# Layer one of a three-layer feature-interaction network: all six full tiles in three rounded terms, the rest tile as squares, and the tail in two column tiles

## The edit

Tiles: `FINE` now holds all six tiles. ScalarE rounds each, VectorE makes four of the low parts, GpSimd two (tiles 2 and 5); high and low parts have two buffers each. From the third chunk on TensorE contracts each tile in three f32r matmuls. The rest: the products are grouped so that the twelve left over are squares; ScalarE squares the loaded fields straight into the rounded tile and, once more, the twelve rows that GpSimd takes the low part of, and VectorE's product of the rest is gone except in the first chunk. The first tile's product is made one chunk ahead (`DVE_AHEAD`), and the slot tables are set anew. The tail: the 39 matmuls of the last 64 rows alternate between output partitions 0 to 63 and 64 to 127; ScalarE copies the second half out, and VectorE adds it.

```diff
-DVE_PAIRS = {slot: (n - 1) % NZ for n, slot in enumerate((0, 5, 7, 10, 15, 17, 20))}
-PE_PAIRS = {slot + 8: t for slot, t in DVE_PAIRS.items() if t < NT}
-PE_PAIRS.update({19: 2, 29: 5, 30: NT})
-del PE_PAIRS[18], PE_PAIRS[28]
+DVE_AHEAD = (39, 36)
+DVE_PAIRS = {0: 1, 5: 2, 10: 3, 15: 4, 19: 5}
+PE_PAIRS = {7: 0, 11: 1, 16: 2, 20: 3, 25: 4, 29: 5, 30: NT}
 PE_G = 1
 PE_LAYER2 = {14 + n: range(5 * n, min(5 * n + 5, F)) for n in range(8)}
 DVE_FIRST = {7: ((1, 0), (1, 1), (1, 2)), 9: ((1, 3), (1, 4), (1, 5), (1, 6))}
 PE_FIRST = {8: ((1, 0), (1, 1), (1, 2)), 9: ((1, 3), (1, 4), (1, 5), (1, 6))}
 DVE_FIRST.update({11 + t: ((2, t),) for t in range(NZ)})
 PE_FIRST.update({12 + t: ((2, t),) for t in range(NZ)})
-DVE_FIRST.update({24 + n: ((3, (n - 1) % NZ),) for n in range(NZ)})
+DVE_FIRST.update({25 + t: ((3, t),) for t in range(NT)})
 PE_FIRST.update({27 + t: ((3, t),) for t in range(NZ)})
 ACT_REST = (27, 2)
-FINE = (2, 5)
-ACT_FINE = {12: 2, 22: 5}
-DVE_FINE = {14: 2, 24: 5}
+FINE = (0, 1, 2, 3, 4, 5)
+ACT_FINE = {0: 0, 4: 1, 9: 2, 14: 3, 19: 4, 22: 5}
+DVE_FINE = {2: 0, 7: 1, 17: 3, 22: 4}
+POOL_FINE = {1: 2, 2: 5}
 SPLIT_FIRST = {10: 1, 19: 2}
 ACT_O0 = 3 * NQ + 3
 DVE_O0 = 3 * NQ + 5
 ACT_Y2 = 22
-ACT_WEIGHTS = {0: (3,), 1: (4, 5), 2: (6,), 3: (7,), 4: (8, 9)}
-DVE_WEIGHTS = {2: 6, 5: 8}
+ACT_WEIGHTS = {0: (3,), 1: (4, 5, 6), 2: (7,), 3: (8, 9)}
+DVE_WEIGHTS = {2: 6, 5: 9}
...
-def last_fine(st, t):
+def fine_before(st, t):
 
     k = FINE.index(t)
-    return (st, FINE[k - 1]) if k else (st - 1, FINE[-1])
+    return (st, FINE[k - 2]) if k >= 2 else (st - 1, FINE[k - 2])
+
+
+def lowered(st, t):
+
+    own = [k for k in FINE if (k in POOL_FINE.values()) == (t in POOL_FINE.values())]
+    return (st - LEAD - 2) * len(own) + own.index(t) + 1
...
-        xb = sb("xb", [RK, 2, CH])
+        xb = sb("xb", [RK, CH])
         z = sb("z", [128, ZR, CH])
-        zb = sb("zb", [RK, CH])
-        zfh = sb("zfh", [128, CH], f32r)
-        zfl = sb("zfl", [128, CH], f32r)
+        zfh = sb("zfh", [128, 2, CH], f32r)
+        zfl = sb("zfl", [128, 2, CH], f32r)
...
-            for q in range(1, NW, 2):
+            for q in (1, 3, 5, 7, 8):
                 low_weights(pool, q)
 
             def low_rest(c, sums):
 
-                pool.wait_ge(zh_ready, c)
+                pool.wait_ge(zh_ready, 2 * c)
                 pool.wait_ge(pool_done, sums)
-                pool.tensor_tensor(zr[RL:RK, :], zb[RL:RK, :], zr[RL:RK, :].bitcast(f32), ALU.subtract)\
+                pool.tensor_tensor(zr[RL:RK, :], xb[RL:RK, :], zr[RL:RK, :].bitcast(f32), ALU.subtract)\
                     .then_inc(zr_ready, 1)
                 pool.wait_ge(zr_ready, c)
+
+            def low_pairs(st, t, sums):
+
+                n = fined(st, t)
+                pool.wait_ge(zfh_ready, n)
+                pool.wait_ge(pool_done, sums)
+                if n > 2:
+                    pool.wait_ge(z_used, used(*fine_before(st, t)))
+                pool.tensor_tensor(zfl[:, n % 2, :], z[:, (st * NT + t) % ZR, :], zfh[:, n % 2, :].bitcast(f32), ALU.subtract)\
+                    .then_inc(zfp_ready, 1)
+                pool.wait_ge(zfp_ready, lowered(st, t))
...
+                if 0 < b // BPC < NCH - 1 and b % BPC in POOL_FINE:
+                    low_pairs(LEAD + b // BPC + 1, POOL_FINE[b % BPC], n + 1)
...
             def high_rest(c):
 
                 st = LEAD + c
-                act.wait_ge(z_ready, made(st, NT))
+                act.wait_ge(xb_in, 16 * c)
                 act.wait_ge(z_used, used(st - 1, NT))
-                act.activation(zr[:, :], zb[:, :], ACT.Copy).then_inc(zh_ready, 1)
+                act.activation(zr[:, :], xb[:, :], ACT.Square).then_inc(zh_ready, 1)
+                act.wait_ge(zh_ready, 2 * c - 1)
+                act.activation(xb[RL:RK, :], xb[RL:RK, :], ACT.Square).then_inc(zh_ready, 1)
 
             def high_pairs(st, t):
 
+                n = fined(st, t)
                 act.wait_ge(z_ready, made(st, t))
-                if fined(st, t) > 1:
-                    act.wait_ge(z_used, used(*last_fine(st, t)))
-                act.activation(zfh[:, :], z[:, (st * NT + t) % ZR, :], ACT.Copy).then_inc(zfh_ready, 1)
+                if n > 2:
+                    act.wait_ge(z_used, used(*fine_before(st, t)))
+                act.activation(zfh[:, n % 2, :], z[:, (st * NT + t) % ZR, :], ACT.Copy).then_inc(zfh_ready, 1)
...
+            act.wait_ge(y2_summed, len(ENDS))
+            act.activation(y2e[:, :], y2_p[TAIL:2 * TAIL, 0:S], ACT.Copy).then_inc(odd_ready, 1)
...
                 if t == NT:
-                    p = RK if c else REST
-                    if c:
-                        dve.wait_ge(xb_in, 16 * c)
-                    if c == 1:
-                        dve.wait_ge(z_used, used(LEAD, NT))
-                    elif c:
-                        dve.wait_ge(zr_ready, c - 1)
-                    to, of = zb[0:p, a:e], [xb[0:p, k, a:e] for k in range(2)]
-                    if c == 0:
-                        to, of = to.rearrange("p (k s) -> p k s", s=S), [xb0[:, k, a // S:e // S, :] for k in range(2)]
-                    dve.tensor_tensor(to, of[0], of[1], ALU.mult).then_inc(z_ready, 1)
+                    dve.wait_ge(rest_in[st], 16)
+                    at = slice(a // S, e // S)
+                    dve.tensor_tensor(zb0[:, at, :], xb0[:, at, :], xb0[:, at, :], ALU.mult).then_inc(z_ready, 1)
                     return
...
-                        dve.wait_ge(zfl_ready, fined(*user))
+                        dve.wait_ge(zfp_ready if user[1] in POOL_FINE.values() else zfl_ready, lowered(*user))
...
+                    if slot == DVE_AHEAD[c > 0] and c + 2 < NCH:
+                        make_pairs(LEAD + c + 2, 0)
...
-                                     op0=ALU.mult, op1=ALU.add).then_inc(tail_ready, 1)
+                                     op0=ALU.mult, op1=ALU.add).then_inc(last_ready, 1)
+            dve.wait_ge(last_ready, 3)
+            dve.wait_ge(odd_ready, 1)
+            dve.tensor_tensor(y2t[:, :], y2t[:, :], y2e[:, :], ALU.add).then_inc(tail_ready, 1)
...
                 if fine(st, t):
-                    k = FINE.index(t)
-                    pe.wait_ge(zfl_ready, fined(st, t))
+                    k, n = FINE.index(t), fined(st, t) % 2
+                    pe.wait_ge(zfp_ready if t in POOL_FINE.values() else zfl_ready, lowered(st, t))
                     if fined(st, t) == 1:
                         pe.wait_ge(w0f_ready, len(FINE))
-                    pe.matmul(o0_p[:, a:e], w0fh[:, k, :], zfh[:, a:e], start=False, stop=False)
-                    pe.matmul(o0_p[:, a:e], w0fl[:, k, :], zfh[:, a:e], start=False, stop=False)
-                    pe.matmul(o0_p[:, a:e], w0fh[:, k, :], zfl[:, a:e], start=False, stop=False).then_inc(z_used, 1)
+                    if t == 0:
+                        pe.wait_ge(o0l_ready, st)
+                    pe.matmul(o0_p[:, a:e], w0fh[:, k, :], zfh[:, n, a:e], start=(t == 0), stop=False)
+                    pe.matmul(o0_p[:, a:e], w0fl[:, k, :], zfh[:, n, a:e], start=False, stop=False)
+                    pe.matmul(o0_p[:, a:e], w0fh[:, k, :], zfl[:, n, a:e], start=False, stop=False).then_inc(z_used, 1)
                     return
...
-                mm = pe.matmul(y2_p[0:TAIL, 0:S], gs[:, i, 0:TAIL], w2s[:, i, :], start=(i == 0), stop=(i == F - 1))
+                at = i % 2 * TAIL
+                mm = pe.matmul(y2_p[at:at + TAIL, 0:S], gs[:, i, 0:TAIL], w2s[:, i, :], start=(i < 2), stop=(i >= F - 2))
             mm.then_inc(y2_summed, 1)
...
-            first[F * k:F * k + F, t], second[F * k:F * k + F, t] = f, (f + REP * t + k) % F
+            first[F * k:F * k + F, t], second[F * k:F * k + F, t] = f, (f + REP * t + k + 1) % F
         g = t // 2 * EXTRA + np.arange(EXTRA)
-        first[R3:, t], second[R3:, t] = g, (g + REP * NT + t % 2) % F
+        apart = np.where(np.isin((g + SHIFTS) % F, np.arange(FORMS * EXTRA, F)), SHIFTS, 0)
+        first[R3:, t], second[R3:, t] = g, (g + (apart if t % 2 else REP * NT + 1)) % F
     g = np.arange(FORMS * EXTRA, F)
+    g = np.concatenate([g, (g - SHIFTS) % F])
     for at in (0, RH, RL):
-        first[at:at + REST, NT] = np.concatenate([g, g])
-        second[at:at + REST, NT] = np.concatenate([(g + REP * NT) % F, (g + REP * NT + 1) % F])
+        first[at:at + REST, NT] = second[at:at + REST, NT] = g
         held[at:at + REST, NT] = True
-    rest = np.zeros((RK, 2, N), np.float32)
-    for k, of in enumerate((first, second)):
-        rest[held[:RK, NT], k] = by_field[of[:RK, NT][held[:RK, NT]]]
+    rest = np.zeros((RK, N), np.float32)
+    rest[held[:RK, NT]] = by_field[first[:RK, NT][held[:RK, NT]]]
```

More of the change, by code:

```diff
@@ L87, in made @@
 def made(st, t):
-    return st * NZ + (t + 1 if st <= LEAD else (t + 1) % NZ + 1)
+    return min(st, LEAD + 1) * NZ + max(st - LEAD - 1, 0) * NT + t + 1
 def fine(st, t):
@@ L203, in cin_kernel @@
         y2t = sb("y2t", [TAIL, S])
```

(43 more changed lines are left out.)

## The computation

```python
# x: (1024, 39, 16); w0: (39*39, 128); w1, w2: (39*128, 128)
for idx in range(3):
    w = weights[idx].reshape(39, fk, 128)      # fk = 39, 128, 128
    out = einsum('bid,bjd,ijs->bsd', x0, xk, w) + biases[idx][None, :, None]
    outs.append(out); xk = out
return sum(concatenate(outs[1:], axis=1), axis=-1)
```

## The kernel as it stood

| what | value |
| --- | --- |
| time, median of 3 runs | 1205.28 us (1204.66 to 1206.19) |
| the profiled execution | 1203.93 us, span 1202.1 us, granted TensorE clock 0.997 |
| busy over the span | TensorE 98%, VectorE 88%, ScalarE 65%, GpSimd 79% |
| chain that ended last | TensorE 93%, VectorE 5% |
| VectorE product of two fields, 128x512 (`z`), 500 to 799 us | mean 1088 ns; 672 to 1390 ns in one chunk |
| VectorE product of the rest, 76x512 (`zb`) | mean 1386 ns |
| ScalarE high part, 128x512 (`zfh`) and 76x512 (`zr`) | mean 632 and 633 ns |
| GpSimd low part of the rest, 12x512 (`zr`) | mean 1283 ns |

### Profiler output for the unedited kernel

One profiled execution on the slowest core, in us unless ns is written; L12 is line 12 of the kernel. 1 busy time (PEld: TensorE's weight loads), 2 busy tenths in 40 slices (PEclk: granted clock), 3 DMA queues, 4 the chain that ended last, 5 costly groups with the idle time before them and its releaser, 6 DMA issues.

```text
span 1202.1 us, 20288 instructions
## 1 busy us (share of the span) xinstructions
PE 1177.0 (98%) x5041; PEld 922.7 (77%) x5041; DVE 1053.0 (88%) x3169; ACT 783.4 (65%) x2601; POOL 944.5 (79%) x967
## 2 busy tenths in 40 slices
PE   5999999999999999999999999999999999999997
PEld 4677878777777778777777777787777777777787
DVE  5899999999998399999999998399999999999284
ACT  4477777767676277777676776277676677777173
POOL 5588888888887288888888888288888898888274
PEclk9999999999999999999999999999999999999999
DMA  7532252333322222222233221222222332221000
GB/s 209 174 107 70 79 174 73 90 92 98 98 87 54 62 72 87 83 78 88 91 97 97 93 72 49 87 64 79 89 79 90 95 98 95 70 73 60 12 6 3
DMA packets 97825, 101.50 MB, mean 84 GB/s; under 512 B 42980, under 2 KB 56900, under 8 KB 97580
## 3 DMA queue, kind: packets, MB, share of 16 engines
q1 hardware_dynamic: 96556, 99.15, 27.3%
q10 hardware_dynamic: 1152, 1.06, 0.3%
HBM read 93.88 MB, written 1.05 MB: 79 GB/s over the span
## 4 chain that ended last, share of the span: by engine, by line
PE 93%; DVE 5%; issue 1%; DMA 1%; ACT 1%; SPq 0%; DVEq 0%; ACTq 0%
PE p L718 23%; PE p L720 23%; PE p L719 23%; PE o_p L690 9%; PE p L747 5%; DVE acc L599 3%; PE g_p L732 1%; PE g_p L733 1%; PE g_p L734 1%; DVE z L564 1%; PE o_p L682 1%; PE o_p L684 1%; PE o_p L683 1%; PE p L774 1%; DMA gs<-w 1%
## 5 line engine op out<-in xcount | busy, mean ns | idle before, releaser
L599 DVE SCALAR_TENSOR_TENSOR acc<-p,xn,acc 128x128 f32<-128x128 f32 x2564 | 701.7, 338 | 91.8 <-PE p L720 89.2
L450 ACT ACTIVATE tm<-p,xn 128x128 f32<-128x128 f32 x2044 | 581.9, 368 | 206.8 <-PE p L720 205.8
L718 PE MATMUL p<-w1h,o0h 128*128 128x512 f32 (+1 forms) x1280 | 558.5, 436 | 6.9 <-DVE o0l L571 2.0
L720 PE MATMUL p<-w1h,o0l 128*128 128x512 f32 (+1 forms) x1280 | 499.3, 390 | 0.0
L719 PE MATMUL p<-w1l,o0h 128*128 128x512 f32 (+1 forms) x1280 | 498.8, 390 | 0.0
L381 POOL TENSOR_TENSOR su<-su,tm 128x512 f32<-128x512 f32 x255 | 352.6, 1383 | 86.7 <-issue 32.7
L718 PEld LDWEIGHTS p<-w1h,o0h 128*128 128x128 f32 x1280 | 241.6, 189 | 86.8 <-DVE acc L599 36.0
L719 PEld LDWEIGHTS p<-w1l,o0h 128*128 128x128 f32 x1280 | 241.8, 189 | 69.4 <-issue 29.9
L720 PEld LDWEIGHTS p<-w1h,o0l 128*128 128x128 f32 x1280 | 241.3, 189 | 51.5
L369 POOL TENSOR_TENSOR su<-tm 128x512 f32<-128x512 f32 x128 | 173.8, 1358 | 86.7 <-ACT tm L450 81.8
L564 DVE TENSOR_TENSOR z<-xs,xa 128x512 f32<-128x512 f32 (+2 forms) x204 | 209.1, 1029 | 0.6 <-DMA gs<-xr 0.4
(11 more groups left out here) (53 smaller groups left out, 727.9 us busy)
## 6 DMA issues: line engine op xcount, KB each, us to landing
xs<-xp SPq DMA_DIRECT2D x187, 256.0 KB, 3.5
xa<-xq SPq DMA_DIRECT2D x93, 256.0 KB, 2.7
xb<-xr SPq DMA_DIRECT2D x31, 304.0 KB
xd<-xe SPq DMA_DIRECT2D x256, 20.0 KB, 2.0
w2s<-w SPq DMA_DIRECT2D x1, 2496.0 KB, 9.3
xn<-xt SPq DMA_DIRECT2D x31, 78.0 KB, 1.8
gs<-w SPq DMA_DIRECT2D x9, 256.0 KB, 7.1
xs<-xp SPq DMA_DIRECT2D x1, 768.0 KB
```

The costliest lines, as they stand in the source:

```text
L450: mul = act.activation(tm[:, k, S * j:S * j + S], p_p[BANK[g]][:, S * j:S * j + S], ACT.Copy, scale=xn[:, b // BPC % 2, b % BPC, i:i + 1])
L599: dve.scalar_tensor_tensor(out=dst, in0=src, scalar=xn[:, b // BPC % 2, b % BPC, i:i + 1], in1=dst if n >= 2 else t0[:, :] if n else b1row ...
L718: pe.matmul(dst, high, wh, start=True, stop=False)
L720: pe.matmul(dst, low, wh, start=False, stop=True).then_inc(p_ready, 1)
```

## Forecast, written ahead of the run

The prediction took TensorE to bound the steady part, with VectorE and GpSimd close behind. From 1205.3 us it took 19 off for matmuls, added 5 for waits and took 3 off for the tail: 1188 us, range 1181 to 1201.

## On the chip

The kernel now needs 20.6% more time.

The changed kernel took 1452.46 us (1450.89 to 1454.88) where the kernel before, measured beside it, took 1204.97 us: a ratio of 1.2055, 95% interval 1.2033 to 1.2077. It is 247 us slower.

The account below looks back on a forecast made before the run.

Parts of the forecast that it names:

- The price of TensorE's own work: TensorE, steady chunks: three rounded terms take 0.69 us per tile against 0.85 plain; 120 tiles save 19 us.
- The tail (the last 64 rows' matmuls in two column tiles): End of kernel: 78 records of 10.2 us partly overlap, less a copy, an add and handovers; 3 us saved.
- The added busy time: Per chunk: ScalarE about 3.2 us more, VectorE 0.1, GpSimd 2.8; VectorE and GpSimd stay just under TensorE.
- the term for waits that reach TensorE: Steady chunks: stretched VectorE products and ScalarE-GpSimd waits cost TensorE 0.15 to 0.2 us per chunk, 5 us in all.
- the forecast's rival: Steady chunks: GpSimd and VectorE stretch each other 0.9 us per chunk, setting the pace; about 1210 us, chance 0.10.

## Afterwards

### Why the prediction was wrong

The forecast was 1188 us, from 1205; the kernel took 1452.

The price of TensorE's own work was right. It was put at 0.69 us for three rounded terms of a tile against 0.85 us plain. In the changed kernel an undisturbed tile starts at 623.23 and the next group at 623.91, 0.68 us. At that price 120 tiles take the forecast 19 us less of TensorE's issue time.

The tail (the last 64 rows' matmuls in two column tiles) was right: 3 us were forecast. Its 78 records take 6.99 us for 10.20, less 0.66 us for the longer end, 2.5 us.

The added busy time was near for GpSimd and low for VectorE. VectorE was to gain 0.1 us per chunk, its product of the rest traded for two more low parts, and gained 1.1 (1053.0 to 1085.4 us over 30 chunks): its low parts took 862 ns on average for 753 before, 13 us in all, and its sums of layer two 714.5 us for 701.7. GpSimd was to gain 2.8, for two low parts, and gained 3.2 (944.5 to 1040.1). ScalarE was to gain 3.2 and gained 2.3 (783.4 to 853.0). In their lengths VectorE and GpSimd do disturb each other: GpSimd's low part took 1515 ns on average, and 1274 once it was moved to another place in the list. The Trainium skill (SBUF — State Buffer, SBUF: two separate sides) says that VectorE instructions with two SBUF inputs and GpSimd's that read SBUF take a shared pair of ports in turn, one holding it for the whole instruction. The trace agrees: at 616.67 a low part began on each of the two engines, and VectorE's took 0.68 us and GpSimd's 1.80, where it took 1.26 in the kernel with it moved. VectorE's product of 128x512 took 672 to 1390 ns in one chunk of the kernel before.

The step that failed is the term for waits that reach TensorE, put at 0.15 to 0.2 us per chunk, 5 us in all. It came to 182 us of added idle time, 6 us per chunk, and behind it 66 us of added busy time. The prediction compared each engine's sum of work in a chunk with TensorE's, and since 32.4 and 32.9 us are less than 33.4, took the rest to be small. It never followed one tile from maker to user. The four engines each run a list in order; what counts is whether an instruction's predecessors in its own list are done when TensorE gets to the user.

For tile 2 they are not. TensorE uses it at slot 16, of the 40 slots (groups of layer two's matmuls) of a chunk. GpSimd made its low part in the block of slots 10 to 19, behind a sum that needs ScalarE's groups of slots 11 and 13, behind the low part of layer two's output, which needs ScalarE's rounding at slot 15, and behind the low part of the fields. In the trace these needs were met in time, and it was GpSimd's own queue that was late: it ended the last sum of the block before just as TensorE reached slot 16. TensorE was out of work at 613.8 us, and GpSimd passed through these from 613.89 to 616.59 without a gap, began the low part at 616.67, and let TensorE go at 618.52: 4.7 us idle. The kernel before showed the same lag: TensorE began slot 16 at 509.61, and GpSimd was through the same three instructions at 513.23, which with 1.3 us for the low part makes a wait of about 5 us. TensorE then ran at half the clock (0.50 granted from 618.5 to 621.4; matmuls 0.43 us apart for 0.23), and the other engines, which had nothing to take from it in the meantime, stood still too. That is why the busy shares of all engines fell, VectorE's from 88% to 75%.

The main cause of the 247 us is this place in GpSimd's list. Moving only that low part to the head of GpSimd's block gave back 144.5 of them: 1308 us, with TensorE's idle time for GpSimd's low parts down from 143.7 to 56.8 us, its busy time down 58 us and the clock back from 0.945 to 0.997. Moving TensorE's matmuls of layer one one to three slots later on top of it gave 37 us more (1271 us), and the idle time for all low parts went from 94.4 to 35.3 us: places were too close elsewhere as well. The wait for VectorE came once per chunk, 1.3 us long in the chunks looked at, at tile 1, whose low part VectorE makes at slot 7 and TensorE used at slot 11. Four slots were too few there, where the kernel before left five; yet tiles 3 and 4 had three slots and did not wait in the same chunks, so the count of slots alone does not foretell it.

What is left, 1271 us against 1206, looks part place and part load, and the forecast's rival (GpSimd and VectorE setting the pace, 1210 us) named only the load. Two subtractions per chunk on GpSimd that nobody waits for cost the kernel before 20 us. With the low part moved and the later slots, making all low parts on VectorE instead of two on GpSimd gave 37 us. That kernel took 1234 us: no matmul waited for a low part, VectorE was busy 98% of the middle, and TensorE's weight loads waited 87 us for its sums (36 before). So in none of these arrangements did the 19 us reach the total. That the rest splits into so much for GpSimd's load, so much for ScalarE's added 2.3 us per chunk and so much for places still too close was not tried and stays open.

One reading deserves care. TensorE's busy time does not hold still when the waits go: it was 1200.6 us in the kernel of 1234 us and 1177.0 before the change, though its matmuls hold it for some 19 us less. A matmul's shown length reaches about 0.17 us past the next start, so waits shorter than that count as busy; they are seen at the weight loads. The Trainium skill (Perfetto Trace Analysis, Tensor Engine Instruction) says that a TensorE end time is computed and not observed, and that the other engines are strict queues; the trace agrees on the first as far as 0.40 us is shown for matmuls that start 0.23 us apart, and on the second as far as GpSimd began the low part of tile 2 only behind all that stands before it in its list.

### What to carry to other kernels

When work moves to another engine in a software pipeline of in-order lists, follow one unit from maker to user before adding up busy times: which instructions stand ahead of it in its own list, what those wait for, and where that engine's list stands, in the old trace, when the user is reached. The rows of the kernel before gave a wait of about 5 us here, and 4.7 was measured. All engines became less busy, and the main cause was a place and not a load. A wait of several microseconds on TensorE cost more than its length: behind 4.7 us of wait the granted clock was 0.50, and seven matmuls took 3.0 us where seven take 1.6.

### What the runs showed of the hardware

Two column tiles overlap: 78 records of 128x64 weights and 128 columns took 6.99 us for 10.20, 1.46 times as fast, although more of them ran at a granted clock of 0.50 (1439.0 to 1444.0 us, before only 1189.2 to about 1192.2). In the first stretch at 0.50 it was 18 records in 1.96 us where it had been 9 in 1.80. How long the same 78 records took moved with the clock: 4.58 us at a granted clock of 1.00 throughout, in the run with GpSimd's low parts and the later slots, and 5.56 us in the run with only the low part moved. The copy and the add took back 0.66 us. Behind a 4.7 us wait of TensorE stood a further stretch of 2.9 us (618.5 to 621.4) at a granted clock of 0.50, while waits for low parts of up to 1.8 us, as in the kernel with the low part moved, left the mean clock at 0.997.
